# Neighbour weights ahead of the gathering in three graph layers, with the statistics of x on ScalarE

## The diff under test

The neighbour weights are multiplied first: `neighbour_job` makes p = h @ Wl for each tile, ScalarE and VectorE split p (`p_hi`, `p_lo`), and `gather_tile` then sums p over the neighbours, straight into the banks from which VectorE adds. The sums and their splits are gone, and so are the splits of untransposed h. The steps of VectorE in a layer are put in another order. The three graph banks are 5, 6, 7 instead of 6, 7, and the split weights have a third slot, so that the weights of a later stage, those of the first two experts too, are split earlier. The mean and variance of x come from ten accumulating activations on ScalarE before the first adjacency block is taken, instead of `bn_stats` on VectorE after the first loop. All five transposes of x come before the second counting loop, the fifth in a bank of its own, and the first two weight splits come later.

```diff
-    take([("xrT", i) for i in range(T)], (0, 1, 2, 3))
+    take([("xrT", i) for i in range(T)], (0, 1, 2, 3, 4))
...
-    take(graph_jobs, (6, 7))
+    take(graph_jobs, (5, 6, 7))
...
+    LAYER_STEPS = [("add", 0), ("stats", 0), ("norm", 0), ("add", 1), ("stats", 1), ("hT", 0), ("norm", 1),
+                   ("add", 2), ("stats", 2), ("hT", 1), ("norm", 2), ("pL", 0), ("add", 3), ("stats", 3),
+                   ("zR", 0), ("hT", 2), ("norm", 3), ("pL", 1), ("add", 4), ("stats", 4), ("zR", 1),
+                   ("hT", 3), ("norm", 4), ("pL", 2), ("zR", 2), ("hT", 4), ("pL", 3), ("zR", 3),
+                   ("pL", 4), ("zR", 4)]
...
+            load_stage(5)
             sp.wait_ge(bank_full, after("qT", T - 1))
             sp.dma_start(xm, x.rearrange("(t p) n -> p t n", p=TP)).then_inc(x_again, 16)
...
# GpSimd
-            pool.wait_ge(counted, 1)
+            pool.wait_ge(counted, 2)
             split_stage(stage_k)
-            pool.wait_ge(counted, 2)
+            pool.wait_ge(counted, T)
             split_stage(stage_v)
-            pool.wait_ge(counted, T)
...
+            split_stage(PRE + 1)
             pool.wait_ge(pos_hi_ready, 1)
...
-                if i == 3:
-                    split_stage(PRE + 1)
...
# ScalarE
-            split_stage(stage_k)
-            split_stage(stage_v)
+            act.wait_ge(x_loaded, 32)
+            for i in range(T):
+                ins = act.activation(xm[:, i, :], h[:, i, :], ACT.Identity, accum_out=x_sum[:, i:i + 1])
+            link(ins)
+            link(act.activation(x_minus_mean[:, :], x_sum[:, :], ACT.Copy, scale=-1.0 / D))
+            for i in range(T):
+                ins = act.activation(xm[:, i, :], h[:, i, :], ACT.Square, bias=x_minus_mean[:, i:i + 1],
+                                     accum_out=x_sq[:, i:i + 1])
+            ins.then_inc(var_ready, T)
...
             xr_hi(4, 1)
+            split_stage(stage_k)
             adj_hi_of(1)
+            split_stage(stage_v)
...
-            for i in range(T - 1):
+            for i in range(T):
                 mo_rms(i)
-            act.wait_ge(bank_full, after("mo", T - 1))
-            for i in range(T):
-                h_hi(0, i)
-            mo_rms(T - 1)
-            split_stage(stage_l(0))
+            p_hi(0, 0)
+            split_stage(stage_l(1))
+            for i in range(1, T):
+                p_hi(0, i)
...
# VectorE
             onehot_loop(0)
-            dve.wait_ge(x_loaded, 32)
-            for i in range(T):
-                x_stats(i)
             adj_lo_of(0)
...
-                for n in range(len(SUMS)):
-                    dve.wait_ge(sums_hi, len(SUMS) * l + n + 1)
-                    minus_hi(sum_part(s_c[1], n), sum_psum(n), sum_part(s_c[0], n)).then_inc(sums_free, 1)
...
# TensorE
             count_block(0)
-            turn_xr(0)
-            turn_xr(1)
-            count_block(1)
-            for i in range(2, T):
+            chunks = chunk_range(pe, 1)
+            for i in range(T):
+                if i == T - 1:
+                    pe.wait_ge(adj_split, 1)
                 turn_xr(i)
+            count_block(1, chunks)
...
+            def neighbour_job(l, i):
+                pe.wait_ge(bank_free, after("hT", l, i))
+                tile_product(start_job(("pL", l, i))[0:TP, :], h_c, i, weights(stage_l(l))).then_inc(bank_full, 1)
+
+            def gather(i, part_adj, part_p, j, start=False, stop=False):
+                return pe.matmul(layer_bank(i)[0:TP, :], adj[part_adj][:, j, i * TW:i * TW + TP],
+                                 p_r[part_p][:, j, :], start=start, stop=stop, skip_group_check=True)
+
+            def gather_tile(i):
+                for j in range(T):
+                    for part in range(2):
+                        if (j, part) != (0, 0):
+                            ins = gather(i, 0, part, j, stop=(j, part) == (T - 1, 1))
+                ins.then_inc(layer_full, 1)
...
+            for i in range(1, T):
+                neighbour_job(0, i)
+                root_job(0, i)
             for l in range(LAYERS):
...
+                for i in range(T):
+                    gather(i, 0, 0, 0, start=True)
...
+                    gather_tile(0)
+                    gather_tile(1)
+                    gather_tile(2)
                     turn(0)
-                    layer_tile(T - 1)
+                    gather_tile(3)
+                    gather_tile(4)
                     turn(1)
...
+                    for i in range(1, T):
+                        if i + 1 < T:
+                            turn(i + 1)
+                        neighbour_job(l + 1, i)
+                        root_job(l + 1, i)
```

More of the change, by code:

```diff
@@ L52, in gps_kernel, with stage_l, w_slot @@
     stage_k, stage_v, stage_q, stage_o = range(4)
+    def stage_l(l):
+        return 4 + 2 * l
     def stage_r(l):
-        return 4 + 2 * l
-    def stage_l(l):
         return 5 + 2 * l
+    def w_slot(s):
+        return s % 2 if s < 4 or s == stage_out else (s - 4) % 3
     PRE = 4 + 2 * LAYERS
@@ L140, in gps_kernel @@
     take(mix, [(n + 3) % BANKS for n in range(BANKS)])
-    graph_jobs = [("zR", 0, i) for i in range(T)]
+    graph_jobs = [(name, 0, i) for i in range(T) for name in ("pL", "zR")]
     for l in range(1, LAYERS):
-        graph_jobs += [("hT", l, 0), ("hT", l, 1), ("zR", l, 0), ("zR", l, 1), ("hT", l, 2), ("zR", l, 2),
-                       ("hT", l, 3), ("hT", l, 4), ("zR", l, 3), ("zR", l, 4)]
-    graph_jobs += [("x2T", i) for i in range(T)] + [("d", 1)]
-    take(graph_jobs, (6, 7))
+        graph_jobs += [("hT", l, 0), ("hT", l, 1), ("pL", l, 0), ("zR", l, 0), ("hT", l, 2), ("pL", l, 1),
+                       ("zR", l, 1), ("hT", l, 3), ("pL", l, 2), ("zR", l, 2), ("hT", l, 4), ("pL", l, 3),
+                       ("zR", l, 3), ("pL", l, 4), ("zR", l, 4)]
+    take(graph_jobs, (5, 6, 7))
+    take([("x2T", i) for i in range(T)] + [("d", 1)], (6, 7))
     JOB = {name: n for n, name in enumerate(JOBS)}
@@ L152, in after @@
         return JOB[name] + 1
-    SPLIT = [n for n in JOBS if n[0] in ("xrT", "v", "kN", "qT", "cw", "hT", "x2T")]
+    SPLIT = [n for n in JOBS if n[0] in ("xrT", "v", "kN", "qT", "cw", "hT", "pL", "x2T")]
     def hi_after(*name):
         return SPLIT.index(name) + 1
[L162 to L171, removed]
+    LAYER_STEPS = [("add", 0), ("stats", 0), ("norm", 0), ("add", 1), ("stats", 1), ("hT", 0), ("norm", 1),
[3 more added lines that the diff above has]
+                   ("pL", 4), ("zR", 4)]
     LAST_STEPS = [("add", 0), ("stats", 0), ("add", 1), ("stats", 1), ("norm", 0), ("add", 2), ("norm", 1),
@@ L249, in rows @@
             return [a[0:TP, :].rearrange("p (t n) -> p t n", t=T) for a in R[n]]
-        xr_c, s_c, x2_c = cols(0), cols(0), cols(0)
-        kn_r, q_c, h_r = rows(1), cols(1), rows(1)
+        xr_c, x2_c = cols(0), cols(0)
+        kn_r, q_c, p_r = rows(1), cols(1), rows(1)
         cw = [a[:, 0:J * D].rearrange("p (j n) -> p j n", j=J) for a in R[0]]
         acc_c = cols(1)
-        def sum_part(a, n):
-            chunks, at = SUMS[n]
-            return a[:, chunks[0]:chunks[-1] + 1, at]
         split_w = [[sb(f"w{n}_{part}", [128, K, D], F32R) for part in ("hi", "lo")] for n in range(2)]
+        split_w.append([a[:, 0:K * D].rearrange("p (k n) -> p k n", k=K) for a in R[0]])
         layer_rows = sb("layer_rows", [TP, 2, 3, D])
@@ L282, in gps_kernel @@
         xr_norm = sb("xr_norm", [TP, 2, T])
+        x_sum = sb("x_sum", [TP, T])
+        x_minus_mean = sb("x_minus_mean", [TP, T])
+        x_sq = sb("x_sq", [TP, T])
         xr_apply = sb("xr_apply", [TP, 4, T])
@@ L315, in gps_kernel @@
         s_hl = [a[:, 0:NS].rearrange("p (s k a n) -> p s k a n", s=4, k=HALF, a=2) for a in R[1]]
-        pos_hl = [a[:, NS:NS + K * EXPERTS].rearrange("p (k n) -> p k n", k=K) for a in R[1]]
+        pos_hl = [R[2][1][:, 3 * BW + n * BW:4 * BW + n * BW].rearrange("p (k n) -> p k n", k=K) for n in range(2)]
         psum = ctx.enter_context(nc.psum_tensor("psum", [128, BANKS * BW], F32))
@@ L350, in degree_psum @@
             return psum[0:TP, first:first + 2]
[L353 to L358, removed]
         layer_bank = bank_at
@@ L504, in _ @@
             load_stage(4)
+            load_stage(5)
             sp.wait_ge(bank_full, after("qT", T - 1))
             sp.dma_start(xm, x.rearrange("(t p) n -> p t n", p=TP)).then_inc(x_again, 16)
-            for s in range(5, 8):
+            for s in range(6, 8):
                 load_stage(s)
@@ L620, in _ @@
                 q_scale(i)
+            split_stage(stage_l(0))
             split_stage(stage_r(0))
@@ L627, in _ @@
             pool.wait_ge(x_again, 16)
[L628 to L632, removed]
-            for i in range(2, T):
-                h_lo(0, i)
-            mixed(3)
-            mixed(4)
-            split_stage(stage_l(0))
+            for i in range(T):
+                mixed(i)
+            split_stage(stage_l(1))
```

(160 more changed lines are left out.)

18 lines of the change are left out of this document (2 added, 16 removed).

## What the kernel has to compute

```python
xn = layernorm(x)                                  # x: 625 x 512, fp32
h, residual = xn, 0.0
for Wl, bl, Wr, g, b in three_layers:              # graph part
    s   = segment_sum(h[src], dst, 625)            # 10,625 edges
    agg = s / maximum(in_degree, 1)
    h   = residual + agg @ Wl.T + bl + h @ Wr.T
    h   = prelu(layernorm(h) * g + b, a)
    residual = h
x = x + h + linear_attention(rmsnorm(xn))          # q, k, v, softmaxes, w_out, rmsnorm
x2 = layernorm(x)
attn = softmax(scales / (dist(x2, positions) + 0.1))          # 128 experts
x = x + einsum("tn,td,nde->te", attn, x2, value_weight) @ out_W.T + out_b
```

## Where the time went without the edit

| what | us |
|---|---|
| median of 3 runs (1937.36 to 1940.43) | 1939.07 |
| profiled execution, time | 1941.65 |
| profiled execution, span | 1939.8 |
| TensorE busy in the span | 1899.0 (98%) |
| VectorE busy | 1566.9 (81%) |
| ScalarE busy | 591.2 (30%) |
| GpSimd busy | 726.7 (37%) |

### Its profile

How to read it: one execution, slowest core, us unless ns; L and a number is a source line. 1 busy time by engine, 2 the same in 40 slices (tenths; PEclk the granted TensorE clock), 3 DMA queues, 4 the chain that set the end, 5 groups by cost and what they waited for, 6 DMA issues and landing times.

```text
span 1939.8 us, 28973 instructions
## 1 busy us (share of the span) xinstructions
PE 1899.0 (98%) x8737; PEld 1529.7 (79%) x8737; DVE 1566.9 (81%) x2072; ACT 591.2 (30%) x679; POOL 726.7 (37%) x331
## 2 busy tenths in 40 slices
PE   6999989999999999999999999999999999999999
PEld 6887777777777777777777777777777777777777
DVE  7665778988888888888888888888888888888886
ACT  3242236232322322232322322323222323232321
POOL 2025444433333333333333333333333333333330
PEclk8999989999999999999999999999999999999999
DMA  5021211322222222222222222222222222222211
GB/s 170 23 57 37 82 44 53 99 83 79 82 80 83 79 86 86 77 85 86 86 86 86 79 83 79 83 78 84 86 84 78 86 86 86 86 85 77 85 56 48
DMA packets 46926, 153.46 MB, mean 79 GB/s; under 512 B 5505, under 2 KB 5630, under 8 KB 46517
## 3 DMA queue, kind: packets, MB, share of 16 engines
q1 hardware_dynamic: 46900, 153.13, 24.2%
HBM read 151.83 MB, written 1.28 MB: 79 GB/s over the span
## 4 chain that ended last, share of the span: by engine, by line
PE 93%; DVE 3%; ACT 1%; issue 1%; DMA 1%; POOL 0%; DVEq 0%; SPq 0%; ACTq 0%
PE psum L1406 30%; PE psum L1405 29%; PE psum L1407 29%; PE psum L1466 2%; PE psum L1620 2%; DMA xm<-x 1%; PE psum L1427 1%; DVE bn L1002 0%; DVE h L1266 0%; DVE h L1269 0%; DVE h L1255 0%; DVE work L1272 0%; DVE h L1012 0%; DVE h L1323 0%; ACT h L944 0%
## 5 line engine op out<-in xcount | busy, mean ns | idle before, releaser
L1353 DVE SCALAR_TENSOR_TENSOR h<-psum,attn,h 125x512 f32<-125x512 f32 x819 | 605.8, 747 | 234.5 <-PE psum L1407 224.1
L1405 PE MATMUL psum<-w_hi,r_hi 128*125 128x512 f32 x1606 | 635.6, 396 | 4.2 <-DVE h L1353 2.7
L1406 PE MATMUL psum<-w_hi,r_lo 128*125 128x512 f32 x1606 | 636.9, 397 | 0.0
L1407 PE MATMUL psum<-w_lo,r_hi 128*125 128x512 f32 x1606 | 635.7, 396 | 0.0
L668 POOL TENSOR_TENSOR t_all<-raw 128x1024 f32<-128x1024 f32 x126 | 304.2, 2414 | 793.3 <-DVE unit_lo L977 670.4
L1405 PEld LDWEIGHTS psum<-w_hi,r_hi 128*125 128x125 f32 x1606 | 299.4, 186 | 82.1 <-DVE h L1353 3.6
L1406 PEld LDWEIGHTS psum<-w_hi,r_lo 128*125 128x125 f32 x1606 | 298.6, 186 | 75.3
L1407 PEld LDWEIGHTS psum<-w_lo,r_hi 128*125 128x125 f32 x1606 | 298.4, 186 | 74.9
L1406 PE MATMUL psum<-unit_hi,r_lo 128*125 128x512 f32 x882 | 350.3, 397 | 0.0
L1405 PE MATMUL psum<-unit_hi,r_hi 128*125 128x512 f32 x882 | 349.5, 396 | 0.0
L1407 PE MATMUL psum<-unit_lo,r_hi 128*125 128x512 f32 x882 | 348.0, 395 | 0.0
(11 more groups left out here) (199 smaller groups left out, 1249.7 us busy)
## 6 DMA issues: line engine op xcount, KB each, us to landing
raw<-L_ffn_value_weight SPq DMA_DIRECT2D x252, 512.0 KB, 3.7
raw<-L_mix_w_qkv SPq DMA_DIRECT2D x3, 1024.0 KB, 12.8
raw<-L_gnn_Wr_t SPq DMA_DIRECT2D x3, 1024.0 KB, 12.7
raw<-L_gnn_Wl_t SPq DMA_DIRECT2D x3, 1024.0 KB, 6.6
raw<-L_ffn_value_weight SPq DMA_DIRECT2D x2, 1024.0 KB, 4.7
xm<-x SPq DMA_DIRECT2D x1, 1250.0 KB
h<-x SPq DMA_DIRECT2D x1, 1120.0 KB
out<-xm SPq DMA_DIRECT2D x5, 224.0 KB
```

Source lines behind the costliest of these rows:

```text
L1353: dve.scalar_tensor_tensor(out=h[:, t, :], in0=bank_at(PAIR_BANK[name])[0:TP, :], scalar=weight(p, kind, t), in1=h[:, t, :], op0=ALU.mult, ...
L1405: pe.matmul(dest, lhs[0], rhs[0], start=start, stop=False, **more)
L1406: pe.matmul(dest, lhs[1], rhs[0], start=False, stop=False, **more)
L1407: return pe.matmul(dest, lhs[0], rhs[1], start=False, stop=stop, **more)
```

## Measured

Change in run time: +0.21%.

| what | us |
|---|---|
| changed kernel, median of 15 runs (1940.18 to 1946.72) | 1943.68 |
| kernel before, median of 15 runs beside them | 1939.63 |
| ratio, changed to before, 95% interval | 1.0021 (1.0013 to 1.0028) |
| changed kernel, profiled execution, time and span | 1946.72 and 1944.9 |
| TensorE, VectorE busy | 1894.7, 1566.9 |

The kernel became slower by about 4 us, or 0.2%, where 11.5 us less were forecast.

What follows compares the result with a forecast made beforehand. TensorE streams expert products from about 340 us, so only the hand-overs between TensorE, VectorE and ScalarE before that could shrink. Terms -3.5, -4, -0.5, -2.5 and -1 sum to -11.5 us: 1927.5 us, range 1918 to 1937.

Steps and rivals of the forecast that it cites:

- Start: Before the first key product: x statistics leave VectorE's chain and the fifth transpose's bank wait goes; -3.5 us of possible -6.
- Layer 0: First graph layer, before its first add: neighbour and root products fill the wait behind the reload of x; -4 us.
- Interval from layer 0 to 1: Graph layers, 43.1 us before: some 40 us of TensorE work, the wait for splitting the six sums goes; -0.5 us.
- Interval from layer 1 to 2: Graph layers, 46.9 us before: some 40 us of TensorE work, the wait for splitting the six sums goes; -2.5 us.
- End of the last layer: Last graph layer: VectorE's chain sets the pace as before, the second expert weight is split earlier; -1 us.
- The expert pairs: From about 340 us: TensorE streams expert products almost without a gap; the change can only move when that stream begins.
- The strongest way to end slower: Graph layers: splitting neighbour products holds TensorE's banks, about 4 us in each of three, clock falls; about 1944 us; slower: 0.07.

## Review

### Why the prediction was wrong

The forecast was 1927.5 us (1918 to 1937); the time was 1943.68 us. The main cause of the loss is one stop in layer 0. The new program places ScalarE's split of the third layer's neighbour weights ahead of the splits of the last two neighbour products, and the load of these weights stands in SyncE's program behind a wait for the end of layer 0. It was issued at 207.69 us; ScalarE waited 12.88 us for it, TensorE filled its three banks and stood still for 8.2 us, then ran 12 products at the lower clock, 0.43 us apart instead of 0.23. The interval between the first adds of layers 0 and 1 rose from 43.1 to 56.0 us. With this one load issued ahead of the wait the interval was 44.8 us and the kernel took 1935.43 us; with the load of the layer's other weights moved up as well, 1933.82 us. Against the kernel before this is a ratio of 0.9964, while the change as it was made had 1.0021: the two late loads cost about 11 us.

A second effect hid part of this loss, and it has nothing to do with the order of the work. The change declares three small tensors, and every buffer behind them moved. The kernel before, with only these three tensors declared and used by nothing, took 1934.28 us against 1940.62: 6.3 us less. If the two effects simply add, the change is about -6 us from the places of buffers and about +10 us from the program, and without the late loads the program brings nothing that these runs can tell from zero (ratios to the kernel before of 0.9964 with the program repaired and 0.9966 with the buffers moved alone, with intervals that overlap almost wholly).

So without the late loads the time would lie in the forecast's range, but through the places of the buffers and not for the reasons given. One of these reasons fails already on the trace of the kernel before. The intervals were to become shorter because TensorE no longer waits, between gathering and weights, for the splitting of the six sums. There was no such wait: VectorE splits the sums of a layer from 166.91 and from 211.83 us on, for 3.11 us each, and TensorE is busy throughout (kernel before, two stretches of 20 us; behind the length, the busy time and number of instructions of TensorE):

```profile
160.00:180.00 20.00, 20.00 (x109) 17.56 (x108) 6.49 (x12) 4.85 (x8) 9.87 (x4) 1.00 0.15 53
200.00:220.00 20.00, 20.00 (x113) 17.53 (x112) 12.08 (x21) 7.08 (x12) 11.43 (x6) 1.00 0.44 127
```

Two tile products of h with the other weights run while the sums are split. In the 43.1 us of the first interval TensorE was busy for 42.4 us, so there was under 1 us to save.

Point by point:

- *Start: -3.5 us forecast for taking the statistics of x off VectorE and giving the fifth transpose a bank of its own; 0.4 us got at the first key product.* The scaling of x began 1.8 us earlier (22.28 instead of 24.06 us), but five transposes now stand ahead of the second counting loop, 4.4 us of TensorE instead of 1.9. The wait ahead of the first key product did not go, it grew from 2.87 to 4.68 us. The forecast named what would work against it, the later split of the key weights, and gave it too little: GpSimd's split (4.54 us) began at 35.39 us, and the first key product came at 39.98 us instead of 40.40. By the last query product the lead was a lag of 2.0 us (120.97 against 118.94); 1.2 us of it is a wait for the split of the weights of v at 81.74 us. Other executions of the same program up to there had the last query product at 119.5 to 120.4 us.
- *Layer 0: -4 us forecast for filling the wait for the reload of x with products.* From the last query product to the first add the time fell from 57.9 to 56.2 us, and with the lag of the start the first add came 0.4 us later. In six executions of the changed kernel and its variants it came at 175.83 to 177.21 us, in two with the old program at 176.61 and 176.83, so start and layer 0 together changed nothing that shows. The filling happened: TensorE was busy for 20.00 us and not 17.46 between 140 and 160 us. But more work now stands ahead of the first add: ten tile products and 14 matmuls of the gathering, 134 x 512 = 68,608 columns, where before five root products, all 25,200 columns of the sums and one tile product were 62,064. At 0.233 us for 512 columns (14 of them took 3.26 us) that is 3.0 us more. The forecast counted the columns of a layer and not those ahead of its first add; and it took the add of tile 1, at 179.63 us, for the first. This is read from diff and trace; no run took it apart.
- *Interval from layer 0 to 1: -0.5 us forecast, +12.9 measured.* This is the step that failed and made the kernel slower: the forecast took the interval for some 40 us of TensorE work with a little waiting to save, and did not follow the order of loads and splits in the programs of SyncE and ScalarE through the layer. What came in its place is the late load, with TensorE's stop of 8.2 us and the lower clock behind it. With both loads early the interval is still 1.7 us longer than before.
- *Interval from layer 1 to 2: -2.5 us forecast, -2.1 measured* (46.9 to 44.8). The size is near, but by luck as far as the traces show. In the kernel before a norm operation of VectorE took 3.10 us here instead of 0.72, beside a weight split of GpSimd (VectorE's and GpSimd's timelines):

```profile
224.36 3.10 DVE L1266 SCALAR_TENSOR_TENSOR h<-h,mean_var,layer_rows 125x512 f32<-125x512 f32 x1
222.30 4.62 POOL L590 TENSOR_TENSOR w_lo<-raw,w_hi 128x2048 fp32r<-128x2048 f32 x1 [6.16 <-ACT w_hi L724]
```

  In the changed kernel the same operation took 0.75 us, as no weight split ran beside it. No run took this apart.
- *End of the last layer: -1 us forecast for the earlier split of the second expert weight.* From the last layer's first add to the end of the attention weights it took 61.5 us instead of 62.4 (to 339.51 and 329.27 us): -0.9. Variants of the changed kernel had 59.9 to 64.1 us, so the size is not firm. In the kernel before, that split ran from 297.00 us on beside an operation of VectorE that took 1.88 us; in the changed kernel the same operation took 0.55 us.
- *The expert pairs: no change forecast, 5.0 us less measured over 61 pairs,* 25.07 us for a pair instead of 25.17.
- *The strongest way to end slower, 1944 us.* The time came out there, but not by that way: it held that splitting five neighbour products would hold the banks for 4 us in each of three layers. With both loads early both intervals are 44.8 us, so there is no hold of that size; there was one stop, in one layer. That the number agrees is luck.

A fast repair of the stop shows how such costs move. With the load left late and only ScalarE's split put behind the last neighbour product, TensorE's stop went (interval 44.8 us), but the kernel took 1944.61 us: GpSimd's part of the two weight splits then ran beside the first norm of layer 1 and held two of VectorE's operations for 4.22 and 4.79 us instead of 0.75, and the next interval grew to 52.7 us.

### What to carry to other kernels

Before pricing a wait that a change removes, look whether the engine that limits the time stands still there at all. When a change moves a split or a copy to an earlier place in one engine's program, follow its input back to the load, and the load back to the waits that stand ahead of it in the queue that issues it; an engine that works in order, as ScalarE did here, hands the wait to everything behind it. Then ask beside which other engine's work the moved piece will run. And where a change of a per cent or less also declares buffers, time the old program with these buffers in place first.

### What the runs showed of the hardware

VectorE's `scalar_tensor_tensor` with two tensors in SBUF (h and the gain row) was held while GpSimd subtracted 128 x 2048 elements, and ended 0.55 us after GpSimd each time (3.74 us with one load early, 4.22 and 4.79 us with the split put later, instead of 0.75; 3.10 us in the kernel before, ending 0.54 us after). The add of h, with one tensor in PSUM, and the statistics ran at their usual 0.75 and 0.69 us beside the same GpSimd operation, as at 222.75 and 223.53 us in the kernel before. With the GpSimd operation moved ahead of it by an earlier load, the norm operation took 0.75 us. The Trainium skill, "GPSIMD Engine Reference", section Specifications, says that GpSimd shares its SBUF interfaces with VectorE and that VectorE instructions with two SBUF inputs contend with it; these traces agree.

The places of buffers changed TensorE's pace by 0.4%: in the kernel before, three starts in each pair of experts that was looked at, about 2.1 to 2.6 us after ScalarE's first split, came 0.24 to 0.27 us after the one ahead, where 0.23 is usual, together 0.07 of the 0.10 us; with three tensors of 20 bytes a partition declared earlier these late starts are gone. The place of the loop in TensorE's instruction stream, moved by 135 instructions in a run of the changed kernel, made no difference (25.07 us). What in the places matters stays open.
